# A decoder layer with experts: expert units of four rows, key search spread over the MLP, biases by DMA, row sums of the cross attention by a matmul with ones

## The chip, the cores and the metric

The kernel runs on one core of a Trainium2 chip. The metric is the time of one execution of the whole program on the device, in microseconds (us).

## The reference

The layer takes eight sequences of 512 tokens with 512 features, all in float32, and a context of 120 rows for each. It has three blocks, each with a residual and a layer norm behind it.

```python
# self attention: 16 heads of 32, rotary positions, causal mask
x = layernorm(x + softmax(rope(x @ Wq.T) @ rope(x @ Wk.T).T / 32 + mask) @ (x @ Wv.T) @ Wo.T + bo)
# cross attention to 120 context rows, masked where key index > query index
x = layernorm(x + softmax((x @ Wq2.T + bq) @ (c @ Wk2.T + bk).T * 32**-0.5, mask) @ (c @ Wv2.T + bv) @ Wo2.T + bo2)
# experts: for each token and each of 4 heads, two top-8 searches over 128 keys,
# top 8 of the 64 sums give 8 of 8192 experts, with softmax weights over the 8
w = silu(einsum(x, down_embed[idx])) * softmax(scores)
y = einsum(w, up_embed[idx]) + (silu(x @ Wg.T) * (x @ Wu.T)) @ Wd.T
x = layernorm(x + y)
```

So each token reads 32 expert rows, and a row of `table` is the down and the up embedding side by side, 1024 floats (4 KB).

## The kernel before

One batch is one sequence; the batches are a loop of eight. Tokens stand on the 128 partitions in four tiles (`TT`), features in four chunks (`CC`). Each engine has its own program, and semaphores order them; the order of the work on an engine is the order in which it is written.

**Stages of a batch.** START: Q and K projections (`project_qk`), the last `down` of the batch before, V, rotary positions on DVE (`rope_parts`, two products; `rope_sum`, which adds the half whose even and odd partitions SP's DMAs `swap`). Self attention: 16 units of four heads and one token tile: scores on PE (`S`), row maximum on DVE (`self_max`), exponentials with row sums on ACT (`self_exp`), transposes on PE, their copy on ACT, values on PE. After four units DVE inverts the sums (`invert_sums`), PE transposes the inverses (`spread_sums`), ACT copies them (`take_spread`) and DVE multiplies (`divide`). Then the output projection and the norms (`residual_norms`), whose residual already holds the bias that POOL has added to `xres` (L1331, L1337: four additions of 128x512 each). Cross attention: four units in the same form, each with its own inversion, spread and division; the exponentials are 16 ACT instructions a unit with an accumulator read behind each (L797). Then the output projection, norms, the query for the key search and the similarities.

**The MLP stage** has 16 chunks. For each PE runs `gate_up(k)` and `down(k-1)`, ACT the Silu of the gate, DVE the product `hidden(k)`. Gate buffers and hidden buffers are two each, so `gate_up(k)` waits for `hidden(k-2)`, and `down(k)` for `hidden(k)`. Beside the chunks, DVE runs the key search and the experts. In chunks 0 to 3 it does `route(b, k)`, the key search of one token tile, which ends in the indices. From chunk 4 on it does expert steps, nine or so a chunk (`MLP_STEPS`), each in front of `hidden(k)`.

**Experts.** A unit is one head of one token tile: eight rows for each token. POOL gathers a row for all 128 tokens by one indirect DMA (512 KB) into one of 16 slots of `rowsG` (`gather`, L1315), in pairs, and waits before each pair until the rows that the slots held have been added (`rows_used`). The first ten units (`WIDE`) are wide: two products of four rows with `x2` on DVE (`product`, L1081), the sum of each row on ACT by an accumulating copy (`expert_sums`, L740), Silu for eight (`expert_silu`), the weighting on DVE (`weigh`), and eight additions of a weighted up row into `y3` (`add_row`, L1117). The order of a unit q on DVE is: the two products of unit q+1, the weighting of q, the eight additions of q (`wide_step`, 11 steps). The other six units are narrow: DVE makes the dot products itself (18 steps).

Nine units run in the MLP stage of their own batch; the other seven are deferred into the next batch, where lists say how many steps stand at each place: `START`, `BESIDE_SELF`, `BESIDE_OUT`, `BESIDE_CROSS`, `BESIDE_LAST`. POOL's program follows the same lists for the gathers. After the last batch a short tail does the seven units with PE for the additions.

## Time and profile before

| | |
|---|---|
| time, median of 3 runs | 3942.07 us (3933.58 to 3950.62) |
| time of the profiled execution | 3943.4 us |
| its span, first to last instruction | 3941.7 us |
| mean granted TensorE clock | 0.891 of full speed |
| busy: PE, DVE, ACT, POOL | 3108.7, 2573.2, 1438.4, 1185.9 us |
| DMA | 762.39 MB, 193 GB/s on average |
| chain that ended last | DVE 32%, PE 25%, DMA 16%, issue 14%, ACT 6%, POOL 6% |

Busy time is an average over stages with different limits, and a busy PE is not PE at its peak. The chain is followed back from the last instruction through whatever released each step; "issue" is time in which an engine waited for nothing that the profile shows.

### The profile page before, as it was taken

Reading aid. Unit: us, or ns where it says so; the run is one execution under the profiler, and the core shown is the slowest. Engines: PE = TensorE matmul, PEld = TensorE weight load, DVE = VectorE, ACT = ScalarE, POOL = GpSimd, SP = SyncE. Lnnn points to the kernel's source line nnn. Section 1 sums busy time; section 2 is a strip of 40 time slices with the busy share of each in tenths; the row PEclk is TensorE's granted clock in tenths of the full one; section 3 lists DMA queues with packets and bytes.
Section 4 is the critical chain, followed back from the end, with each engine's and each line's share of the span. In section 5 each row is a group of like instructions: output and inputs, shape, how many; then the busy total and the mean of one; then the engine's idle time right before and its main releaser. Section 6 shows DMA issues by size and latency. Waiting matters only on the chain.

```text
span 3941.7 us, 47809 instructions
## 1 busy us (share of the span) xinstructions
PE 3108.7 (79%) x14384; PEld 1621.7 (41%) x14384; DVE 2573.2 (65%) x5477; ACT 1438.4 (36%) x4520; POOL 1185.9 (30%) x1125
## 2 busy tenths in 40 slices
PE   8897778967889679876789768896788967889654
PEld 4552345423553235532355324552345423553221
DVE  3475667846687567865678557784667856687543
ACT  4522254322642225432352324522254322642221
POOL 1014422244123442234321333214422234123332
PEclk9998898978989889998899889898899978999777
DMA  3136744567346773366554665446753567346653
GB/s 121 51 143 247 271 164 136 201 235 282 118 144 240 259 251 130 135 249 245 212 166 166 219 253 201 148 155 240 264 177 133 201 233 281 123 144 240 218 203 139
DMA packets 214264, 762.39 MB, mean 193 GB/s; under 512 B 25424, under 2 KB 26832, under 8 KB 211920
## 3 DMA queue, kind: packets, MB, share of 16 engines
q0 software_dynamic: 150016, 545.33, 39.1%
q1 hardware_dynamic: 63952, 213.55, 15.2%
q8 instruction: 132, 2.16, 0.2%
q14 instruction: 164, 1.34, 0.1%
HBM read 733.61 MB, written 8.39 MB: 188 GB/s over the span
## 4 chain that ended last, share of the span: by engine, by line
DVE 32%; PE 25%; DMA 16%; issue 14%; ACT 6%; POOL 6%; SPq 1%; DVEq 0%; POOLq 0%; ACTq 0%
DMA rowsG<-table_dram,idx 13%; DVE y L1117 13%; POOL rowsG L1315 6%; PE S L405 5%; PE T L495 4%; PE M L397 4%; DVE rowsG L1081 4%; ACT vp L797 3%; DMA swapped<-sined 3%; DVE top1i L1036 2%; PE S L451 2%; PE T L397 2%; ACT vp L788 2%; DVE top L1034 1%; PE S L471 1%
## 5 line engine op out<-in xcount | busy, mean ns | idle before, releaser
L1315 POOL DMA_INDIRECT rowsG<-table_dram,idx x1024 | 1071.8, 1047 | 2143.9 <-DVE y L1117 1502.7
L620 PE MATMUL S<-ring,qT 128*128 128x512 f32 x1024 | 603.2, 744 | 451.9 <-DVE qT L1182 451.9
L1081 DVE TENSOR_TENSOR rowsG<-rowsG,x 128x2048 f32<-128x2048 f32 x172 | 392.8, 2291 | 744.6 <-DMA rowsG<-table_dram,idx 744.4
L740 ACT ACTIVATE rowsG<-rowsG 128x512 f32<-128x512 f32 x688 | 423.8, 617 | 1010.0 <-DVE rowsG L1081 1009.4
L1117 DVE SCALAR_TENSOR_TENSOR y<-rowsG,gall,y 128x512 f32<-128x512 f32 x944 | 744.7, 789 | 27.0
L620 PEld LDWEIGHTS S<-ring,qT 128*128 128x128 f32 x1024 | 240.5, 243 | 803.6 <-DVE qT L1182 451.5
L609 PE MATMUL T<-actT,ring 128*128 128x512 f32 x1024 | 450.7, 593 | 0.0
L495 PE MATMUL T<-identf,vp 128*128 128x128 f32 (+1 forms) x1792 | 294.0, 305 | 164.7 <-ACT vp L788 93.2
L731 ACT ACTIVATE pT<-T 128x512 f32<-128x512 f32 (+3 forms) x512 | 264.9, 558 | 213.4 <-PE T L495 213.1
L495 PEld LDWEIGHTS T<-identf,vp 128*128 128x128 f32 (+1 forms) x1792 | 222.7, 155 | 243.3 <-issue 203.2
L788 ACT ACTIVATE vp<-S,nmax 128x256 f32<-128x256 f32 (+3 forms) x512 | 262.9, 535 | 111.6 <-DVE nmax L959 111.5
L959 DVE TENSOR_REDUCE nmax<-S 128x2 f32<-128x1024 f32 (+3 forms) x256 | 199.1, 819 | 154.5 <-PE S L454 154.5
L609 PEld LDWEIGHTS T<-actT,ring 128*128 128x128 f32 x1024 | 194.0, 190 | 243.1 <-issue 242.2
L1089 DVE CUSTOM_DVE_ANT_0 rowsG<-rowsG,x 128x512 f32<-128x512 f32 x336 | 218.0, 690 | 22.4 <-issue 20.8
L609 PE MATMUL M<-actT,ring 128*128 128x512 f32 x512 | 230.2, 592 | 0.0
L609 PE MATMUL O<-actT,ring 128*128 128x512 f32 x512 | 230.2, 592 | 0.0
L797 ACT ACTIVATE vp<-S,nmax 128x120 f32<-128x120 f32 x512 | 175.8, 411 | 15.2 <-DVE nmax L965 15.2
L405 PE MATMUL S<-ring,xT 128*128 128x512 f32 x384 | 180.2, 624 | 0.0
L397 PE MATMUL M<-xT,ring 128*128 128x512 f32 x320 | 156.2, 611 | 4.3 <-issue 4.3
L397 PE MATMUL T<-actT,ring 128*128 128x128 f32 (+1 forms) x768 | 124.9, 316 | 34.2 <-ACT actT L731 27.9
L609 PEld LDWEIGHTS O<-actT,ring 128*128 128x128 f32 x512 | 97.3, 190 | 123.2 <-issue 123.2
L609 PEld LDWEIGHTS M<-actT,ring 128*128 128x128 f32 x512 | 97.3, 190 | 122.5 <-issue 122.5
(152 smaller groups left out, 3741.6 us busy)
## 6 DMA issues: line engine op xcount, KB each, us to landing
ring<-pieces_dram SPq DMA_DIRECT2D x336, 512.0 KB, 5.0
swapped<-sined SPq DMA_DIRECT2D x128, 128.0 KB, 3.1
rowsG<-table_dram,idx POOLq DMA_INDIRECT x1024, 6.4
xT<-x_feat_dram SPq DMA_DIRECT2D x8, 1024.0 KB, 6.6
xres<-x_tok_dram SPq DMA_DIRECT2D x8, 1024.0 KB, 8.7
out_dram<-y POOLq DMA_DIRECT2D x32, 256.0 KB, 3.6
ctxT<-ctx_feat_dram SPq DMA_DIRECT2D x8, 240.0 KB, 8.6
bo_all<-rows_dram SPq DMA_DIRECT2D x2, 256.0 KB, 5.6
```

Of the source, the lines that this page charges most:

```text
L397: last = mm(dst[:, columns], lhsT=w[:, c, (j % 2) * P:(j % 2 + 1) * P], rhs=rhs[:, c, columns], start=(c == 0), stop=(c == CC - 1))
L405: last = mm(dst.rearrange("p (s f) -> p s f", s=2), lhsT=lhs[:, c, columns], rhs=w[:, c], start=(c == 0), stop=(c == CC - 1))
L495: last = nc.tensor.transpose(T[0:size, bank, dst:dst + P], prob[:, hh, k * size:(k + 1) * size], identf[:, :])
L609: last = mm(gu_banks[k % 2][side], lhsT=w[:, c, (k % 2) * P:(k % 2 + 1) * P], rhs=actT[:, c, :], start=(c == 0), stop=(c == CC - 1))
L620: last = mm(accs[t], lhsT=hid[k % 2][:, t * P:(t + 1) * P], rhs=w, start=(k == 0), stop=(k == CHUNKS - 1))
L731: return nc.scalar.activation(dst, src, ACT.Identity, bias=bias, scale=scale)
L740: last = nc.scalar.activation(row, row, ACT.Identity, accum_out=dots[:, t, h * TOPK + e:h * TOPK + e + 1])
L788: last = nc.scalar.activation(prob[:, hh, 0:width], S[:, hh, 0:width], ACT.Exp, bias=nmax[:, u % 2, hh:hh + 1], accum_out=rsum[:, g % 2, t ...
L797: last = nc.scalar.activation(prob[:, hh, t * LKV:(t + 1) * LKV], S[:, hh, t * LKV:(t + 1) * LKV], ACT.Exp, bias=nmax[:, u % 2, hh * TT + ...
L1081: v.tensor_tensor(rows_, rows_, bc(x2[:, t, :], 1, [P, TOPK // 2, D]), ALU.mult).then_inc(prod_ready, 1)
L1117: ins = v.scalar_tensor_tensor(out=y3[:, t, :], in0=rowsG[:, g % SLOTS, D:EROW], scalar=gall[:, t, column:column + 1], in1=base, op0=ALU.m ...
L1315: g.indirect_dma_start(out=rowsG[:, n % SLOTS, :], out_offset=None, in_=table, in_offset=bass.IndirectOffsetOnAxis(ap=idx[:, t, e:e + 1], ...
```

## The change

Six edits, all in one:

1. **Units of four rows.** A wide unit has two halves of four rows with their own product, sums, Silu and weighting (`weigh_half`). The order on DVE is now: the product of the following half, the four additions of this half, the weighting of the following half (12 steps for eight rows). In the tail too the Silu and the weighting go by halves.
2. **Key search spread.** `route` runs in chunks 0, 1, 5 and 9 instead of 0 to 3; the softmax weights are made for two tiles at a time (chunks 2 and 10, with two Exp instructions on ACT in chunks 1 and 9). Expert steps begin in chunk 2. Chunks with a search in them have no steps, the others six to ten.
3. **Places.** The deferred steps are 120 instead of 119, and stand elsewhere: START 24 (28 before), beside self 39 (26), beside the output projection 8 (10), beside cross 30 (38), last 19 (17).
4. **Biases by DMA.** POOL issues one accumulating DMA for all four tiles of `xres` instead of four additions, twice a batch; the second waits until all four tiles have been transposed, and the norms wait for the whole DMA.
5. **Row sums of the cross attention.** The exponentials run without an accumulator. PE multiplies the transposed exponentials with a tile of ones (`cross_sums`), which gives the sums already spread; DVE takes the reciprocal of 128x512 from PSUM in `divide`. Inversion, transposes and ACT's copy of the spread fall away in the cross attention.
6. **Rotary sums.** `rope_sum(0)` comes behind `add_mlp`. `rope_sum(2)`, which stood before the first unit, and its like (first unit of a group) now stand in a group's second unit, and `rope_sum(2g+3)` in its fourth instead of its third.

```diff
-WIDE_STEPS = TOPK + 3
+HALF = TOPK // 2
+WIDE_STEPS = 2 * (HALF + 2)
-MLP_STEPS = [4, 8] + [9] * 8 + [8, 7]
+ROUTES = (0, 1, 5, 9)
+WEIGHTS_AT = (2, 10)
+MLP_STEPS = [0, 0, 6, 10, 10, 0, 10, 10, 10, 0, 10, 10, 10, 10, 8, 4]
-START = (4, 3, 0, 7, 7, 5, 2)
-BESIDE_SELF = (2, 1, 2, 1, 2, 1, 2, 1, 2, 1, 2, 1, 3, 2, 2, 1)
-BESIDE_OUT = (2, 3, 2, 3)
-BESIDE_CROSS = (8, 0, 5, 5, 5, 5, 5, 5)
-BESIDE_LAST = (3, 3, 3, 8)
+START = (4, 3, 2, 5, 5, 4, 1)
+BESIDE_SELF = (3, 2, 2, 2) * 3 + (4, 3, 3, 2)
+BESIDE_OUT = (2, 2, 2, 2)
+BESIDE_CROSS = (6, 0, 4, 4, 4, 4, 4, 4)
+BESIDE_LAST = (3, 3, 3, 10)
...
+            def cross_sums(b, u):
...
+                for hh in range(GROUP):
+                    last = mm(M[HD * hh:HD * (hh + 1), :], lhsT=ones[0:LKV, :], rhs=pT[0:LKV, hh, :], start=True, stop=True)
+                last.then_inc(spread_done, 1)
...
                         last = nc.scalar.activation(prob[:, hh, t * LKV:(t + 1) * LKV], S[:, hh, t * LKV:(t + 1) * LKV],
-                                                    ACT.Exp, bias=nmax[:, u % 2, hh * TT + t:hh * TT + t + 1],
-                                                    accum_out=rsum[:, g % 2, t, hh:hh + 1])
+                                                    ACT.Exp, bias=nmax[:, u % 2, hh * TT + t:hh * TT + t + 1])
...
                 dve.wait_ge(pv_done, at(b, UNITS, u))
+                if n >= CC:
+                    dve.wait_ge(spread_done, at(b, SPREADS, n + 1))
+                    v.reciprocal(rinvs[:, :], M[:, :]).then_inc(spread_ready, 1)
...
+            def weigh_half(b, q, half):
+
+                t, h = divmod(q, EH)
+                part = slice(h * TOPK + half * HALF, h * TOPK + (half + 1) * HALF)
+                dve.wait_ge(silu_ready, at(b, SILUS, 2 * q + half + 1))
+                link(v.tensor_tensor(gall[:, t, part], act_out[:, t, part], soft[:, t, part], ALU.mult))
...
             def wide_step(b, q, s):
-                if s < 2 and q + 1 < WIDE:
-                    product(b, q + 1, s)
-                elif s < 2:
-                    dot(b, q + 1, s)
-                elif s == 2:
-                    weigh(b, q, True)
+                half, s = divmod(s, HALF + 2)
+                following = 2 * q + half + 1
+                if s == 0 and following < 2 * WIDE:
+                    product(b, following // 2, following % 2)
+                elif s == 0:
+                    dot(b, WIDE, 0)
+                elif s <= HALF:
+                    add_row(b, q, half * HALF + s - 1)
+                elif following < 2 * WIDE:
+                    weigh_half(b, following // 2, following % 2)
                 else:
-                    add_row(b, q, s - 3)
+                    dot(b, WIDE, 1)
...
                 rope_parts(b, 1)
-                rope_sum(b, 0)
                 beside(2)
                 if not first:
                     add_mlp(b - 1, rows_left(deferred_steps(3)[0]))
+                rope_sum(b, 0)
                 rope_sum(b, 1)
...
                     if i == 0 and g > 0:
                         divide(b, g - 1)
-                        if g < CC - 1:
-                            rope_sum(b, 2 * g + 2)
                     if i == 1 and g < CC - 1:
                         rope_parts(b, 2 * g + 3)
-                    if i == 2 and g < CC - 1:
+                        rope_sum(b, 2 * g + 2)
+                    if i == 3 and g < CC - 1:
                         rope_sum(b, 2 * g + 3)
...
                 for k in range(CHUNKS):
-                    if k < TT:
-                        route(b, k)
-                    if k == TT:
+                    if k in ROUTES:
+                        route(b, ROUTES.index(k))
+                    if k == WEIGHTS_AT[0]:
                         product(b, 0, 0)
-                        product(b, 0, 1)
-                        route_weights(b)
-                    if k >= TT:
-                        for n in mlp_steps(k):
-                            expert_step(b, n)
+                    if k in WEIGHTS_AT:
+                        route_weights(b, WEIGHTS_AT.index(k))
+                    if k == WEIGHTS_AT[0]:
+                        weigh_half(b, 0, 0)
+                    for n in mlp_steps(k):
+                        expert_step(b, n)
                     hidden(b, k)
...
+            def add_bias(bias, done):
+
+                pool.sem_inc(pool_gate, 1)
+                pool.dma_start(xres[:, :, :], bias[:, :].unsqueeze(1).to_broadcast([P, TT, D]),
+                               accum_op=ALU.add).then_inc(done, 16)
...
                 pool.wait_ge(x_in, at(b, 16, 16))
-                for t in range(TT):
-                    g.tensor_tensor(xres[:, t, :], xres[:, t, :], bo_all[:, :], ALU.add).then_inc(xb_ready, 1)
+                add_bias(bo_all, xb_ready)
...
-                for t in range(TT):
-                    pool.wait_ge(xt_done, at(b, 2 * TT, t + 1))
-                    g.tensor_tensor(xres[:, t, :], xres[:, t, :], bo2_all[:, :], ALU.add).then_inc(xb2_ready, 1)
+                pool.wait_ge(xt_done, at(b, 2 * TT, TT))
+                add_bias(bo2_all, xb2_ready)
```

## Rows read from the trace of the kernel before

**Rows 1.** Timeline of PE, one batch: start, duration, engine, line, operation, tiles, count, idle before.

```profile
1417.87 7.03 PE L397 MATMUL T<-xT,ring 128*128 128x512 f32 x16
...
1651.71 7.13 PE L609 MATMUL T<-actT,ring 128*128 128x512 f32 x16
...
1668.98 7.03 PE L609 MATMUL T<-actT,ring 128*128 128x512 f32 x16
...
1679.28 3.60 PE L609 MATMUL O<-actT,ring 128*128 128x512 f32 x8
...
1891.33 7.03 PE L397 MATMUL T<-xT,ring 128*128 128x512 f32 x16
```

**Rows 2.** Windows of that batch: busy us of each engine, granted clock, DMA share, GB/s.

```profile
1418.00:1449.00 31.00, 27.97 (x69) 12.07 (x71) 23.29 (x44) 3.66 (x6) 19.07 (x18) 1.00 0.85 280
...
1460.00:1538.00 78.00, 68.95 (x707) 41.48 (x708) 54.38 (x100) 57.81 (x180) 9.98 (x10) 0.96 0.37 126
...
1569.00:1617.00 48.00, 36.17 (x282) 24.02 (x281) 39.19 (x84) 35.01 (x154) 14.16 (x14) 0.82 0.50 176
...
1652.00:1700.00 48.00, 48.00 (x113) 21.21 (x113) 45.08 (x186) 10.04 (x17) 16.76 (x17) 1.00 0.63 246
1700.00:1891.50 191.50, 132.37 (x266) 55.76 (x265) 104.09 (x115) 56.92 (x175) 71.07 (x68) 0.85 0.68 241
```

**Rows 3.** Timeline of DVE in the MLP stage of that batch.

```profile
1672.28 0.69 DVE L1182 TENSOR_TENSOR qT<-qT,M 128x512 f32<-128x512 f32 x1
...
1683.72 0.69 DVE L1182 TENSOR_TENSOR qT<-qT,T 128x512 f32<-128x512 f32 x1
...
1741.36 2.29 DVE L1081 TENSOR_TENSOR rowsG<-rowsG,x 128x2048 f32<-128x2048 f32 x1 [7.58 <-DMA rowsG<-table_dram,idx]
...
1762.80 2.29 DVE L1081 TENSOR_TENSOR rowsG<-rowsG,x 128x2048 f32<-128x2048 f32 x1 [5.57 <-DMA rowsG<-table_dram,idx]
```

**Rows 4.** Instructions by line: busy us, mean ns of one, idle before and its releasers.

```profile
L1315 POOL DMA_INDIRECT rowsG<-table_dram,idx x1024 | 1071.8, 1047 | 2143.9 <-DVE y L1117 1502.7 <-issue 412.4 <-DVE idx L1061 159.8
L1117 DVE SCALAR_TENSOR_TENSOR y<-rowsG,gall,y 128x512 f32<-128x512 f32 x944 | 744.7, 789 | 27.0
...
L1081 DVE TENSOR_TENSOR rowsG<-rowsG,x 128x2048 f32<-128x2048 f32 x172 | 392.8, 2291 | 744.6 <-DMA rowsG<-table_dram,idx 744.4
...
L797 ACT ACTIVATION_READ_ACCUMULATOR vp<-S,nmax 128x1 f32 x512 | 132.5, 259 | 0.0
...
L973 DVE RECIPROCAL rinv<-rsum 128x16 f32<-128x16 f32 x64 | 15.9, 249 | 38.2 <-ACT vp L788 19.5 <-ACT vp L797 17.9
...
L1102 DVE RECIPROCAL act_out<-act_out 128x8 f32<-128x8 f32 x42 | 8.5, 203 | 1.5
```

**Rows 5.** Timeline of POOL in the MLP stage.

```profile
1661.88 1.07 POOL L1315 DMA_INDIRECT rowsG<-table_dram,idx  x1 [9.38 <-DVE idx L1061]
...
1708.74 0.99 POOL L1315 DMA_INDIRECT rowsG<-table_dram,idx  x1 [26.04 <-DVE y L1117]
```

**Rows 6.** Windows of 10 us within the first MLP chunks.

```profile
1670.00:1680.00 10.00, 10.00 (x25) 4.40 (x24) 9.38 (x42) 0.60 (x1) 7.70 (x8) 1.00 1.02 409
1680.00:1690.00 10.00, 10.00 (x24) 4.37 (x23) 9.35 (x40) 1.88 (x2) 2.27 (x2) 1.00 1.03 417
```

**Rows 7.** Timelines of POOL, DVE and PE in the START of that batch.

```profile
1425.25 4.93 POOL L1331 TENSOR_TENSOR xres<-xres,bo_all 128x512 f32<-128x512 f32 x4
1426.57 4.95 DVE L1117 SCALAR_TENSOR_TENSOR y<-rowsG,gall,y 128x512 f32<-128x512 f32 x2
...
1449.71 0.45 PE L454 MATMUL S<-maskh,identh 128*128 128x128 f16 x4
...
1460.01 0.69 DVE L953 TENSOR_TENSOR qT<-qT,swapped 128x512 f32<-128x512 f32 x1 [4.02 <-DMA swapped<-sined]
```

**Rows 8.** The page's DMA issues: KB each, median us to landing.

```profile
rowsG<-table_dram,idx POOLq DMA_INDIRECT x1024, 6.4
...
xres<-x_tok_dram SPq DMA_DIRECT2D x8, 1024.0 KB, 8.7
```

More of the change, by code:

```diff
@@ L96, in mlp_steps @@
 def mlp_steps(k):
-    first = sum(MLP_STEPS[:k - TT])
-    return range(first, first + MLP_STEPS[k - TT])
+    first = sum(MLP_STEPS[:k])
+    return range(first, first + MLP_STEPS[k])
 def unit_of(n):
@@ L112, in rows_left @@
     q, s = unit_of(n)
-    done = s - 3 if q < WIDE else s - TOPK - 2
-    return q * TOPK + max(0, done) // 2 * 2
+    if q < WIDE:
+        half, s = divmod(s, HALF + 2)
+        return q * TOPK + half * HALF + min(HALF, max(0, s - 1)) // 2 * 2
+    return q * TOPK + max(0, s - TOPK - 2) // 2 * 2
 def deferred_rows(place):
@@ L737, in expert_sums @@
                 act.wait_ge(prod_ready, at(b, 2 * WIDE, 2 * q + half + 1))
-                for e in range(half * TOPK // 2, (half + 1) * TOPK // 2):
+                for e in range(half * HALF, (half + 1) * HALF):
                     row = rowsG[:, (q * TOPK + e) % SLOTS, 0:D]
@@ L909, in _ @@
                 batch(b, False)
[L910 to L913 removed]
+            for h in range(2 * NOW_UNITS + 1, 2 * EUNITS):
+                expert_sums(NB - 1, h // 2, h % 2)
+                expert_silu(NB - 1, h // 2, h % 2)
         @block.vector
@@ L1277, in _ @@
                 batch(b, False)
-            for half in range(2):
-                product(NB - 1, WIDE, half)
+            for h in range(2 * NOW_UNITS + 1, 2 * NOW_UNITS + 4):
+                product(NB - 1, h // 2, h % 2)
             add_mlp(NB - 1, NOW)
@@ L1285, in _ @@
                         product(NB - 1, q + 1, half)
-                weigh(NB - 1, q, True)
+                for half in range(2):
+                    if q > NOW_UNITS or half > 0:
+                        weigh_half(NB - 1, q, half)
                 if q >= NOW_UNITS + 2:
```

110 lines of the change are left out of this document (52 added, 58 removed).

## Prediction, made before the changed kernel ran

> **What bounds the kernel now.** I read the windows of one steady batch first, then the PE and DVE timelines of its longest stage, then the waits, and the START last. Durations are those of one profiled execution. A batch takes 473.5 us from one first Q projection to the next (1417.87 to 1891.33), and the kernel is eight of these chained. Half of a batch is the MLP: `gate_up(0)` starts at 1651.71 and the next batch's Q projection follows at 1891.33, 239.6 us [rows 1]. PE needs 10.3 us a chunk there when nothing holds it (1668.98 to 1679.28, with gate and up of one chunk 6.9 and a `down` 3.4), so 16 gate/ups and the 15 `down`s before the next projection would take 161 us [rows 1]. The other 78 us are waiting: the windows show PE busy throughout the first 48 us and 132 of the next 191.5 us, at a granted clock of 0.85 [rows 2].
>
> The reader sees why in the DVE timeline: a product of 2.29 us comes after a wait of 7.58 us for gathered rows, and the next unit's first product, again after 5.57 us, comes 21.4 us after this one's (1741.36, 1762.80) [rows 3]. It is a loop of latencies. Sixteen slots are two units of eight rows; unit q+1's products stand ahead of unit q's additions, and its rows were asked for only while unit q-1 was added. So a unit costs additions, issue, landing, product in series. The totals say the same of both ends: POOL waits 1502.7 us for additions, DVE 744.4 us for rows [rows 4]. Before that POOL is simply stopped: it issues 16 gathers from 1661.88 at some 1.3 us each, and the next at 1708.74 after 26.04 us idle [rows 5], because the loop does not begin before the fourth key search is done. DMA is not full: share 0.68 at 241 GB/s in the window with the loop [rows 2], but 409 and 417 GB/s over two 10 us windows with gathers and weights together [rows 6].
>
> **Part 1: the MLP.** After the edit a unit is four rows: product of half h+1, four additions of h, weighting of h+1. Sixteen slots are now four halves, so the rows of h+1 were asked for while h-3 was added, two full halves before they are wanted. That is two times the DVE work of a half: a product 2.2, four additions at 0.79, weighting 0.2, sum 5.6 us [rows 3, 4], so over 11 us of grace against a median landing of 6.4 us [rows 8]. Latency leaves the loop; what is left is throughput, and three engines have to be counted.
>
> DVE: a key search with its hidden product takes 11.4 us (1672.28 to 1683.72) [rows 3]. A ten-step chunk is 1.67 halves, 9.3 us, and 0.7 for the hidden product: 10.0 us. Chunk 2 has the first product, a weighting that waits for ACT (about 2.6 us) and six steps: 12.5 us. So DVE ends chunk 0 at about 1662.5 (two steps more stand before the MLP now, 1.4 us), then 1674, 1686.5, 1706.5 after chunk 4, 1718 after the search in 5, 1748 after 8, 1759.5 after 9, 1800 after 13 and 1813 at the end. PE, at 10.3 us a chunk and never ahead of DVE, reaches the next Q projection at 1815 instead of 1891.3: **-76 us**, with no wait for rows or ACT. POOL issues at 1.3 us a gather, 5.2 a half, below DVE's 5.6; and since the first additions now come at about 1682, its 26 us pause goes.
>
> DMA: by the last product 76 gathers of 0.524 MB and 18 weight pieces of 0.524 MB must have landed, 49.3 MB from 1662 on. At 409 GB/s [rows 6] that is 121 us, hidden; at the 280 GB/s of the START window, which ran at share 0.85 [rows 2], it is 176 us, rows at 1838, about 12 us of product, additions and chunk behind them, so 1850 and only -41 us. A ten-step chunk wants 3.5 MB of rows and 0.79 MB of weights, 416 GB/s; the searches in chunks 5 and 9, which consume nothing, are where DMA catches up. The rate nearest in kind is that of the MLP's own windows, so I take most of the gain: **-63 us**, with 13 left for weightings that wait for ACT (four sums and a Silu take about as long as four additions), for late rows, and for xT and the first weights of the next batch, which have 24 us instead of 56 before they are wanted. The added Exp, its table loads and three small DVE operations fall into the search chunks, where ACT waits anyway.
>
> **Part 2: the START.** The bias additions on POOL take 4.93 us, and the two DVE additions beside them, which should take 1.6 us, take 4.95 [rows 7]. The second `rope_parts`, the swap and all of the START come behind them. At 1460.01 DVE then ends a 4.02 us wait for the swapped halves of `rope_sum(2)` and only after that addition takes the first maximum, though PE had the first scores by 1450.2 [rows 7]. The change takes the additions off POOL (about 3.4 us back), moves `rope_sum(2)` into the first group (4.0 and 0.7), and takes six steps out of places 3 to 6 (4.5 us at 0.75, a little under an addition). That is over 12 us; the scores bound it at 10.5 (1460.7 against 1450.2) unless they come earlier too. Against it stand two accumulating DMAs of 1 MB, which no row prices: the cheapest is an xres load of 1 MB, 8.7 us to land [rows 8], off the path; the dearest is twice that on a stage where DMA is already at share 0.85, so nothing gained. Results are wanted only at the norms, about 100 and 50 us later. I take **-9 us**, bounds 0 and -12.
>
> **Part 3: self attention.** 13 more steps, 9.8 us of DVE at 0.75, into 78 us where DVE is busy 54.4 [rows 2]: 5.9 us idle in each of four groups, against up to 3.0 us added. One place is tight: `rope_sum(2g+3)` now comes in the group's last unit, just ahead of the scores that need it. **+2 us**, bounds 0 and +10 (all exposed).
>
> **Part 4: cross attention.** ACT loses 64 accumulator reads a batch (259 ns each, so at most 4.1 us a unit; they overlap the next exponential, so I take about a third) and a copy a unit: some 1.9 us a unit off ACT's chain [rows 4]. PE gets four 512-wide matmuls of few columns for four transposes, less than the 3.6 us that eight full records take [rows 1], on a PE with 12 us to spare there [rows 2]. DVE gets a reciprocal over 128x512 in place of one over 128x16 with a copy (0.7 us together). No such reciprocal stands in the trace. Like any 512-wide operation it would take 0.7 us; but 8 elements take 203 ns and 16 take 249 ns, 5.75 ns an element, which gives 3.1 us [rows 4]. The slope is of the same operation, so I take 3.1. DVE's cross stage is 39.2 us busy of 48 [rows 2]; 12.4 come, 2.8 of inversions and 8 steps (6.0) go: 42.8 us, and DVE becomes its bound. **+2 us**, bounds -7 (at 0.7 us, ACT's gain shows) and +6 (also the last reciprocal on the way to the output projection).
>
> The Trainium skill, "VectorE: DVE Perf Modes", section on the 8-slice pipeline, says that reciprocal is an iterative divide with a repeat count of 8; read as eight cycles of 0.96 GHz for each element that is an estimate of 4.3 us, 1.2 us more a unit, and the whole sum would be some 38 us higher, about 3451 us. The two rows give 5.5 cycles, and the sum goes by them.
>
> **The rest.** Two steps fewer around the output projection and two more before the key search: **+1 us**. The last 141 us (DVE without a next batch) keep their form: 0.
>
> **Sum.** Seven batches with deferred steps: -63 -9 +2 +2 +1 = -67, 469 us; the first batch has no deferred work: -63 +2, 61 us. 530 us off the profiled execution's 3943.4 us (span 3941.7) is 3413 us. The median of the runs, 3942.07 us, is practically the same base.
>
> **Rivals.**
> (a) *DMA bounds the MLP.* Rates near 280 to 300 GB/s, -41 to -50 us a batch there: 3943 - 8 x 45 - 35 = about 3550 us. For it: share 0.85 gave only 280 GB/s in the START, and the demand of 416 is above every sustained rate of the profile. Against it: 409 and 417 GB/s in the MLP itself. The Trainium skill, "DMA: Bandwidth & Descriptors", Specifications, has about 358 GB/s as a core's share of HBM; both windows exceed it here, and by that figure 49.3 MB would take an estimated 138 us, still under PE's 161.
> (b) *Everything fits*, -76 and the scores earlier: 3943 - 8 x 74 - 80 + 10 = about 3280 us. For it: grace of 11 us against 6.4.
> (c) *The loop doesn't lose its latency*: a product still stands ahead of additions in DVE's order, so one late gather stops it; if each half waits 3 us still, 18 halves eat 54 of the 76 us: 3943 - 8 x 22 - 40 = about 3730 us. Against it: there is twice the depth.
> (d) *Slower: the bias DMA blocks the gathers.* It stands in POOL's software queue ahead of deferred gathers, and if an accumulating 1 MB holds that queue, all deferred DVE steps behind it stall, in the START and in the cross attention. It decides when the two together hold DVE for more than 76 us a batch (530 us over seven), 38 us each against 8.7 us for a plain load; at 45 us each the kernel would be at 3413 + 7 x 90 = 4043 us. Nothing in the profile points there but that it shows no accumulating DMA at all.
>
> **How the numbers follow.** Forecast 0.50, (a) 0.22, (b) 0.13, (c) 0.09, (d) 0.04, and 0.02 for no change (gains and exposed steps cancelling). A measurement of this kernel tells about 0.5% (20 us) from no change. Faster: 0.94, same 0.02, slower 0.04. The range 3310 to 3590 us holds the forecast, most of (a) and the near part of (b); it leaves out (c), (d) and the far end of (b). All my bounds at once would give 3195 and 3720.
>
> **What would show it.** Right: the batch period falls to about 407 us; the MLP from `gate_up(0)` to the next Q projection takes 175 to 180 us with PE's clock near full; DVE's wait for rows and POOL's wait for additions fall to under a third; POOL has no pause after its 16th gather; 32 reciprocals of about 3.1 us; the first maximum follows the first scores within 2 us. Wrong: chunks of 13 us with DMA share near 1 (a); DVE waits of 3 us at each product with POOL idle (c); long waits of START steps for rows behind the bias DMA (d); a cross stage that grows by more than 6 us, or self units held by DVE.

## The result and the profile after

The changed kernel took 3401.44 us (median of 4 runs, 3396.59 to 3402.47) against 3938.8 us for the kernel before beside it: a ratio of 0.863, 95% interval 0.861 to 0.865. The profiled execution has a span of 3399.8 us, 541.9 less than before, at a mean granted clock of 0.956 (0.891 before).

PE is the engine of the matmuls, DVE that of vector operations, ACT that of activations; POOL issues the gathers and SP the other loads. The stages are read from PE's timeline, as in [rows 1]. One batch after: first Q projection, first scores, first transposes, `gate_up(0)`, next Q projection.

```profile
1216.87 7.03 PE L404 MATMUL T<-xT,ring 128*128 128x512 f32 x16
...
1246.86 2.09 PE L458 MATMUL S<-kT,qT 32*128 32x512 f32 x8 [2.36 <-ACT vp L747]
...
1253.02 1.09 PE L502 MATMUL T<-identf,vp 128*128 128x128 f32 x8 [1.44 <-ACT vp L805]
...
1441.94 7.13 PE L625 MATMUL T<-actT,ring 128*128 128x512 f32 x16
...
1622.70 7.03 PE L404 MATMUL T<-xT,ring 128*128 128x512 f32 x16
```

The batch takes 405.8 us (1216.87 to 1622.70), the MLP 180.8 us of it. With the same marks in every batch, the means of batches 1 to 6 are (us; self attention is counted from its first transposes to the projection of the context's keys, cross attention from its first scores to the transposes of the normed rows behind its output projection; the first batch, which has no deferred steps, in brackets):

| stage | before | after | predicted difference | difference |
|---|---|---|---|---|
| first Q projection to first scores | 30.1 | 29.9 | 0 | -0.2 |
| first scores to first transposes | 14.9 | 6.2 | -9 | -8.7 |
| self attention | 77.1 | 74.2 | +2 | -2.9 |
| cross attention | 59.3 (59.6) | 61.2 (52.4) | +2 (+2) | +1.9 (-7.2) |
| MLP to next Q projection | 237.8 | 180.8 | -63 | -57.0 |
| the stretches between these | 54.5 | 54.4 | +1 | -0.1 |
| period | 473.7 | 406.8 | -67 | -66.9 |

DVE takes the first row maximum of that batch 0.7 us after PE has masked the first scores (1249.49).

```profile
1248.88 0.61 PE L461 MATMUL S<-maskh,identh 128*128 128x128 f16 x4
...
1250.19 2.35 DVE L971 TENSOR_REDUCE nmax<-S 128x2 f32<-128x1024 f32 x2
```

Windows of the batch shown, in the columns of [rows 2]: START, self attention, cross attention, MLP.

```profile
1217.00:1247.00 30.00, 27.64 (x69) 12.01 (x67) 20.79 (x42) 6.42 (x15) 10.19 (x10) 0.99 0.94 316
1253.10:1326.40 73.30, 67.57 (x707) 40.46 (x708) 60.07 (x116) 55.92 (x176) 17.85 (x18) 1.00 0.47 160
1357.60:1418.80 61.20, 47.30 (x318) 24.62 (x318) 53.80 (x93) 26.84 (x85) 8.07 (x8) 0.89 0.36 103
1442.00:1622.70 180.70, 167.61 (x378) 72.79 (x377) 148.05 (x318) 69.75 (x196) 119.42 (x91) 0.97 0.86 327
```

PE, which stood for long stretches of this stage [rows 2], is now busy in 167.6 of the 180.7 us of the MLP, at a clock of 0.97, and DMA's share is 0.86. By line, against [rows 4]:

```profile
L1338 POOL DMA_INDIRECT rowsG<-table_dram,idx x1024 | 1293.3, 1263 | 1343.6 <-DVE y L1137 747.9 <-issue 377.7 <-DVE idx L1075 151.7
L1137 DVE SCALAR_TENSOR_TENSOR y<-rowsG,gall,y 128x512 f32<-128x512 f32 x944 | 708.6, 751 | 22.7
L1096 DVE TENSOR_TENSOR rowsG<-rowsG,x 128x2048 f32<-128x2048 f32 x172 | 394.4, 2293 | 260.3 <-DMA rowsG<-table_dram,idx 221.3 <-issue 33.1 <-DVE gall L1113 3.7
...
L994 DVE RECIPROCAL rinvs<-M 128x512 f32<-128x512 f32 x32 | 107.3, 3355 | 17.1 <-PE O L530 16.9
```

DVE's waits for rows fell from 744.4 to 221.3 us, POOL's for additions from 1502.7 to 747.9. The reciprocal that no row of before priced takes 3.36 us (3.1 forecast). One line went the wrong way: a gather's issue takes 1263 ns where it took 1047. The timelines of POOL and of DVE in the MLP show how.

```profile
1471.19 0.99 POOL L1338 DMA_INDIRECT rowsG<-table_dram,idx  x1 [0.30 <-issue]
1472.48 2.47 POOL L1338 DMA_INDIRECT rowsG<-table_dram,idx  x1 [0.30 <-issue]
...
1478.29 2.85 POOL L1338 DMA_INDIRECT rowsG<-table_dram,idx  x1 [0.30 <-issue]
...
1514.20 1.49 POOL L1338 DMA_INDIRECT rowsG<-table_dram,idx  x1 [11.00 <-DVE y L1137]
```

```profile
1471.80 2.29 DVE L1096 TENSOR_TENSOR rowsG<-rowsG,x 128x2048 f32<-128x2048 f32 x1
...
1477.99 2.29 DVE L1096 TENSOR_TENSOR rowsG<-rowsG,x 128x2048 f32<-128x2048 f32 x1
```

The two products end at 1474.09 and 1480.28, and the issues that began inside them end at 1474.95 and 1481.14, both 0.86 us behind a product's end. An issue beside neither product nor additions takes 0.99 us. In the whole program 155 of the 1024 issues begin inside a product; they take 2.38 us on average and end 0.84 to 0.90 us behind it, but for six that began within 0.03 us of its start. In the kernel before none of the 1024 began inside a product. The Trainium skill, "SBUF — State Buffer", section "SBUF: two separate sides", says that a DVE operation with two SBUF inputs and a GpSimd operation that reads SBUF exclude one another for the whole of the instruction that began first; if a gather's issue counts as such an operation, these four rows agree where the product began first. Where the issue began first they do not: the one at 1471.19 ran 0.38 us into the product of 1471.80, which took its 2.29 us all the same.

What POOL waits for in this MLP (us, times, longest):

```profile
POOL rowsG L1338 <- DVE y L1137: 27.4, 8, 11.0
POOL rowsG L1338 <- issue: 24.1, 79, 0.3
```

Of the 27.4 us, 21.4 are the two pauses behind the searches of chunks 5 and 9 (11.00 at 1514.20 above, 10.39 at 1559.02). Otherwise POOL issues one gather after another: 88 in this stretch, mean 1340 ns. A half unit of four costs POOL 4 x (1.34 + 0.30) = 6.6 us, and DVE 5.6 us by the prediction's sum; PE, at the prediction's 10.3 us a chunk and 1.67 halves a chunk, goes on by one half in 6.2 us.

### The profile page after: what moved, and what is told of

Same layout as the page of the kernel before. It is cut to its first block, busy times and chain, and to the rows that moved or that the text cites. A ratio compares the mean times of both kernels' runs of the same rounds, so it can differ in the third digit from the quotient of the medians.

```text
span 3399.8 us, 47781 instructions
## 1 busy us (share of the span) xinstructions
PE 2981.0 (88%) x14512; PEld 1543.1 (45%) x14512; DVE 2615.3 (77%) x5556; ACT 1418.3 (42%) x4086; POOL 1348.3 (40%) x1077
## 3 DMA queue, kind: packets, MB, share of 16 engines
q14 instruction: 164, 1.34, 0.1%
## 4 chain that ended last, share of the span: by engine, by line
PE 36%; DVE 28%; issue 14%; DMA 13%; ACT 4%; POOL 4%; SPq 0%; DVEq 0%; POOLq 0%; ACTq 0%
DMA rowsG<-table_dram,idx 10%; DVE y L1137 9%; PE S L412 6%; PE M L404 5%; PE T L404 4%; POOL rowsG L1338 4%; PE T L502 4%; DVE rowsG L1096 3%; DVE rinvs L994 3%; PE S L458 3%; DMA swapped<-sined 2%; PE S L636 2%; ACT vp L805 2%; DVE rowsG L1104 2%; DVE top1i L1050 2%
## 5 line engine op out<-in xcount | busy, mean ns | idle before, releaser
L1338 POOL DMA_INDIRECT rowsG<-table_dram,idx x1024 | 1293.3, 1263 | 1343.6 <-DVE y L1137 747.9
L1137 DVE SCALAR_TENSOR_TENSOR y<-rowsG,gall,y 128x512 f32<-128x512 f32 x944 | 708.6, 751 | 22.7
L1096 DVE TENSOR_TENSOR rowsG<-rowsG,x 128x2048 f32<-128x2048 f32 x172 | 394.4, 2293 | 260.3 <-DMA rowsG<-table_dram,idx 221.3
L636 PE MATMUL S<-ring,qT 128*128 128x512 f32 x1024 | 498.3, 633 | 98.4 <-DVE qT L1206 98.3
L636 PEld LDWEIGHTS S<-ring,qT 128*128 128x128 f32 x1024 | 202.9, 202 | 380.9 <-issue 256.1
L502 PE MATMUL T<-identf,vp 128*128 128x128 f32 (+1 forms) x1792 | 273.7, 290 | 73.2 <-ACT vp L813 35.3
L502 PEld LDWEIGHTS T<-identf,vp 128*128 128x128 f32 (+1 forms) x1792 | 204.3, 146 | 153.8 <-issue 116.9
L1345 POOL DMA_DIRECT2D out_dram<-y x32 | 18.5, 580 | 430.0 <-DVE y L1022 427.0
L747 ACT ACTIVATE actT<-S 128x512 f32<-128x512 f32 x56 | 32.5, 596 | 334.8 <-PE S L576 334.8
## 6 DMA issues: line engine op xcount, KB each, us to landing
xres<-bo_all POOLq DMA_DIRECT2D x16, 1024.0 KB, 11.5
xres<-x_tok_dram SPq DMA_DIRECT2D x8, 1024.0 KB, 11.9
```

The source lines that it names most:

```text
L502: last = nc.tensor.transpose(T[0:size, bank, dst:dst + P], prob[:, hh, k * size:(k + 1) * size], identf[:, :])
L636: last = mm(accs[t], lhsT=hid[k % 2][:, t * P:(t + 1) * P], rhs=w, start=(k == 0), stop=(k == CHUNKS - 1))
L747: return nc.scalar.activation(dst, src, ACT.Identity, bias=bias, scale=scale)
L1096: v.tensor_tensor(rows_, rows_, bc(x2[:, t, :], 1, [P, HALF, D]), ALU.mult).then_inc(prod_ready, 1)
L1137: ins = v.scalar_tensor_tensor(out=y3[:, t, :], in0=rowsG[:, g % SLOTS, D:EROW], scalar=gall[:, t, column:column + 1], in1=base, op0=ALU.m ...
L1338: g.indirect_dma_start(out=rowsG[:, n % SLOTS, :], out_offset=None, in_=table, in_offset=bass.IndirectOffsetOnAxis(ap=idx[:, t, e:e + 1], ...
```

## The experiments

All are edits of the changed kernel; ratios are to the kernel before, beside the changed kernel's 0.863 (0.861 to 0.865). Stage times are of one profiled execution of each kernel. Where an edit leaves a stage alone, its mean differs all the same: 178.9 to 180.8 us for the MLP, with the changed kernel's own the highest, and 60.7 to 61.2 for the cross attention. Smaller differences than these are not told.

**Units of eight rows, the rest kept.**

```diff
-                half, s = divmod(s, HALF + 2)
-                following = 2 * q + half + 1
-                if s == 0 and following < 2 * WIDE:
-                    product(b, following // 2, following % 2)
+                if s < 2 and q + 1 < WIDE:
+                    product(b, q + 1, s)
...
+                elif s < TOPK + 2:
+                    add_row(b, q, s - 2)
+                elif q + 1 < WIDE:
+                    weigh_half(b, q + 1, s - TOPK - 2)
```

> The loop's expert units are whole units of eight rows again (two products, eight additions, two weighings as twelve steps; gathers of eight rows become free together), while the search stays spread over chunks 0, 1, 5 and 9 and the first unit still starts early. Theory (the 57 us that the MLP lost are the latency of the loop gather, product, sums, SiLU, weighing, addition, which half units hide): the MLP goes from 181 us back to 210 to 230, the period from 407 to about 440 to 455, the time to about 3640 to 3800 us. Rival (the gain is the spread search, which took POOL's pause away, and the half units give little): MLP 181 to 190 us, time 3400 to 3470 us.

4027.38 us, ratio 1.021 (1.018 to 1.025): about 2% slower than the kernel before. MLP 259.6 us (mean of batches 1 to 6), 79 us more than with half units, and outside both forecasts; START, self and cross attention keep their gains. The MLP of one batch, windows and DVE's wait:

```profile
1670.90:1929.40 258.50, 182.18 (x380) 77.62 (x376) 151.85 (x321) 72.40 (x205) 97.86 (x91) 0.85 0.64 231
```

```profile
DVE rowsG L1094 <- DMA rowsG<-table_dram,idx: 93.1, 19, 10.0
```

DVE is as busy as with halves (151.9 and 148.1 us), PE's clock falls from 0.97 to 0.85, and 93 us go to waits for rows at a DMA share of 0.64. That is latency, as the prediction said.

**Searches first, with half units.**

```diff
-ROUTES = (0, 1, 5, 9)
-WEIGHTS_AT = (2, 10)
-MLP_STEPS = [0, 0, 6, 10, 10, 0, 10, 10, 10, 0, 10, 10, 10, 10, 8, 4]
+ROUTES = (0, 1, 2, 3)
+WEIGHTS_AT = (4, 5)
+MLP_STEPS = [0, 0, 0, 0, 6, 10, 10, 10, 10, 10, 10, 10, 10, 10, 8, 4]
```

> Half units as in the changed kernel, but all four searches lie in chunks 0 to 3 of the MLP, the weights in 4 and 5, and the steps of the expert units follow from chunk 4 on at ten a chunk. Theory (the spread of the searches gives part of the gain, because rows 17 and later can be gathered only when the second half of the buffers is free, and the same bytes have to come in the shorter stretch that is left): the MLP grows by 15 to 25 us, the time to about 3520 to 3600 us. Rival (the sum of DVE's work is the same and the order does not matter once units are halves): MLP within 3 us, time within 25 us of 3401.

3404.71 us, ratio 0.863 (0.861 to 0.866), MLP 180.3 us: the theory fell, the rival holds. POOL's pause behind its 16th gather is back, and its waits in the whole MLP are:

```profile
1493.13 0.99 POOL L1338 DMA_INDIRECT rowsG<-table_dram,idx  x1 [22.89 <-DVE y L1137]
```

```profile
POOL rowsG L1338 <- DVE y L1137: 29.7, 9, 22.9
```

29.7 us in place of 27.4: spreading the searches did not remove POOL's pause, it cut it in two (11.0 and 10.4 us, above).

**Both undone: eight rows, searches first.** The two edits above together.

> Units of eight rows as in the run with eight rows, and the searches in chunks 0 to 3 as in the run with the searches first: the whole of the MLP's part undone but the first unit's earlier start, the rest of the change kept. If the two parts were independent, MLP 260 to 262 us as with eight rows alone, time about 4030. Theory (the spread search costs whole units more than it gives them, since a search of 11 us now stands in the middle of a loop that is bound by its own latency; with the searches first the loop is that of the kernel before): MLP 235 to 242 us as before, period about 460 to 466, time 3840 to 3880 us.

3934.28 us, ratio 0.997 (0.995 to 0.998), MLP 248.9 us, period 474.7: between the two forecasts. With whole units a search in the middle of the loop costs 11 us (259.6 against 248.9), with halves nothing. The 11 us that are left to the 237.8 of the kernel before are not settled; the order within a unit differs (there the weighting of a unit stood behind the products of the following one, here ahead of them).

**Bias additions on POOL again.**

```diff
-                add_bias(bo_all, xb_ready)
+                for t in range(TT):
+                    g.tensor_tensor(xres[:, t, :], xres[:, t, :], bo_all[:, :], ALU.add).then_inc(xb_ready, 1)
```

> Only the two bias additions are put back on POOL, as four tensor additions each; all else is the changed kernel. Theory (of the 9 us that the start lost, 3.4 were DVE's additions held up beside POOL's): the stretch from the first scores to the first transposes grows from 6.2 to about 9 to 10 us in batches 1 to 7, and the time by 20 to 30 us, to about 3425 us. Rival (the order of the steps alone gave the gain, POOL's additions lie beside other work): within 5 us of 3401.

3395.46 us, ratio 0.860 (0.858 to 0.863), not told from the changed kernel. DVE is held up as before: three additions beside POOL's four in this kernel's START, and three in the changed kernel's, both from DVE's timeline.

```profile
1216.46 5.12 DVE L1137 SCALAR_TENSOR_TENSOR y<-rowsG,gall,y 128x512 f32<-128x512 f32 x3
```

```profile
1223.26 2.32 DVE L1137 SCALAR_TENSOR_TENSOR y<-rowsG,gall,y 128x512 f32<-128x512 f32 x3
```

The 2.8 us are lost and nobody waits for them: scores come 29.5 us after the first projection, the transposes 6.2 us later, as without them.

**The start's order of before.**

```diff
-START = (4, 3, 2, 5, 5, 4, 1)
-BESIDE_SELF = (3, 2, 2, 2) * 3 + (4, 3, 3, 2)
+START = (4, 3, 0, 7, 7, 5, 2)
+BESIDE_SELF = (2, 2, 2, 2) * 3 + (3, 3, 3, 2)
...
                 beside(6)
+                rope_sum(b, 2)
                 for u in range(SELF_UNITS):
```

`rope_sum(0)`, `rope_sum(2g+2)` and `rope_sum(2g+3)` go back to their old places too.

> The start's order is that of the kernel before: the first three sums of the rotation stand where they stood, 28 steps of the expert units stand ahead of the first row maximum and not 24; the biases still come by DMA, and the MLP and the cross attention are the changed kernel's. Theory (the order alone took the 9 us from the start, the bias additions nothing of it, since POOL's additions in the run with them back cost nothing): from the first scores to the first transposes 12 to 15 us in place of 6.2, self attention within 2 us of 74, time 40 to 70 us more, about 3440 to 3470. Rival (both were needed, or the gain of the order depends on the faster MLP): below 9 us in that stretch, time within 20 us of 3401.

3498.86 us, ratio 0.887 (0.885 to 0.889). From the scores to the transposes 13.4 us in place of 6.2, as the theory has it; self attention 74.9. DVE's timeline ahead of the first maximum:

```profile
1285.41 0.69 DVE L965 TENSOR_TENSOR qT<-qT,swapped 128x512 f32<-128x512 f32 x1 [5.55 <-DMA swapped<-sined]
1286.02 2.35 DVE L971 TENSOR_REDUCE nmax<-S 128x2 f32<-128x1024 f32 x2
```

The first scores stood ready at 1277. The time is 29 us above the forecast's upper end, because the scores too come 4.5 us later (34.4 after the first projection, not 29.9). The trace shows the wait that makes them late. `rope_sum(0)`, which stands ahead of `add_mlp` again, waits for its swapped halves, and PE's V projection, which needs the bank that `add_mlp` reads, waits behind both. The same sum in the kernel before, with the same order, hardly waited:

```profile
1260.72 0.69 DVE L965 TENSOR_TENSOR qT<-qT,swapped 128x512 f32<-128x512 f32 x1 [8.89 <-DMA swapped<-sined]
...
1262.06 10.11 PE L412 MATMUL S<-ring,xT 128*128 128x512 f32 x16 [4.34 <-DVE y L1198]
```

```profile
1433.69 0.69 DVE L953 TENSOR_TENSOR qT<-qT,swapped 128x512 f32<-128x512 f32 x1 [0.18 <-DMA swapped<-sined]
```

PE's wait is 3.6 to 4.5 us in every batch from 1 to 7. What makes the swapped halves late (20.4 us after the first projection, where the kernel before had them at 15.8) was not tried by itself; the bias transfer and the faster MLP both differ from the kernel before.

**Row sums by ACT again.**

```diff
-                                                    ACT.Exp, bias=nmax[:, u % 2, hh * TT + t:hh * TT + t + 1])
+                                                    ACT.Exp, bias=nmax[:, u % 2, hh * TT + t:hh * TT + t + 1],
+                                                    accum_out=rsum[:, (u - SELF_UNITS) % 2, t, hh:hh + 1])
...
-                if n >= CC:
-                    dve.wait_ge(spread_done, at(b, SPREADS, n + 1))
-                    v.reciprocal(rinvs[:, :], M[:, :]).then_inc(spread_ready, 1)
```

Inversion, transposes and the copy of the spread return with it; the places of the steps stay.

> The cross attention's row sums come from ACT's accumulators again, inverted on 16 elements and spread by PE through ACT's M, as in the kernel before; all else is the changed kernel. Theory (in batches 1 to 7 the cross attention is bound by DVE, on which each 128x512 reciprocal lies 3.36 us long; in batch 0, which has no deferred steps of the MLP, by ACT): cross attention 61 to 56 or 57 us in batches 1 to 7 and 52 to 59 us in batch 0, time 25 us less, about 3376. Rival (ACT and PE are the bound there and the reciprocals lie in DVE's slack): cross attention 64 to 68 us, time 20 to 50 us more.

3395.42 us, ratio 0.860 (0.858 to 0.863), not told from the changed kernel. In batches 1 to 6 the cross attention is 59.6 us, 1.6 less, a third of what the theory asked for; in the first batch, which has no deferred steps, 60.5 and not 52.4. The first batch's cross attention, in this kernel and in the changed one:

```profile
149.20:209.70 60.50, 48.38 (x304) 28.98 (x297) 21.56 (x42) 34.06 (x151) 0.00 (x0) 0.83 0.16 33
```

```profile
148.50:200.90 52.40, 44.33 (x318) 23.01 (x318) 31.73 (x38) 26.26 (x83) 0.00 (x0) 0.97 0.19 40
```

Both forecasts missed. Without steps on DVE the whole exchange (accumulator reads, inversions, transposes and copies against the ones matmul and the reciprocal) gives 8 us; where 53.8 us of DVE stand in the 61.2 of a later batch, it costs 1.6 us. That the reciprocals on DVE are what takes the 8 us back there is argued from these windows, not tried by itself. Over the eight batches this part of the change gained nothing that the time can tell.

**The reciprocal ahead of DVE's wait for the products with V.**

```diff
-                dve.wait_ge(pv_done, at(b, UNITS, u))
                 if n >= CC:
+                    dve.wait_ge(attn_ready, at(b, SPREADS, n))
                     dve.wait_ge(spread_done, at(b, SPREADS, n + 1))
                     v.reciprocal(rinvs[:, :], M[:, :]).then_inc(spread_ready, 1)
+                dve.wait_ge(pv_done, at(b, UNITS, u))
```

> In the cross attention the reciprocal of the row sums stands ahead of DVE's wait for the products with V, not behind it; all else is the changed kernel. Theory (DVE sets the pace of the cross attention, and 17 us in all of its idle time lie ahead of these reciprocals, waiting for PE): cross attention 61 to 59 or 60 us, time 5 to 17 us less, 3384 to 3396. Rival (the reciprocal then waits for PE's sums instead, or PE's order sets the pace): cross attention within 0.5 us of 61, time within 5 us of 3401.

3394.65 us, ratio 0.860 (0.858 to 0.861), not told apart by the time; cross attention 60.6 us in every one of batches 1 to 7, 0.6 less than the mean before the edit, and 49.2 in the first batch, not 52.4. The theory asked for 59 to 60 us and the rival for 60.5 to 61.5, so the stage speaks for the rival; the time (7 us less) lies in the theory's range but is not told from nothing. The early reciprocal is worth little in batches 1 to 7, and which theory holds is open.

**The inverse on ACT.**

```diff
+                nc.scalar.activation(rinvs[:, :], M[:, :], ACT.Ln).then_inc(ln_ready, 1)
+                act.wait_ge(ln_ready, at(b, CC, n - CC + 1))
+                nc.scalar.activation(rinvs[:, :], rinvs[:, :], ACT.Exp, scale=-1.0).then_inc(spread_ready, 1)
...
-                    v.reciprocal(rinvs[:, :], M[:, :]).then_inc(spread_ready, 1)
```

> In the cross attention the spread row sums are inverted on ACT, as the exponential of minus the logarithm in two 128x512 instructions, not by DVE's reciprocal of 3.36 us; all else is the changed kernel. Theory (DVE sets the pace of the cross attention in batches 1 to 7, ACT has room: busy in 29 of its 61 us): cross attention 61 to 52 to 57 us, time 30 to 65 us less. Rival (the chain scores, row maximum, exponential, transposes, products sets it, and ACT is a part of that chain, so that two more instructions there lengthen it): cross attention 61 to 66 us, time 0 to 40 us more.

3428.28 us, ratio 0.868 (0.866 to 0.870), cross attention 65.1 us. The rows by line show that it put more on ACT than two exponentials:

```profile
L828 ACT ACT_TABLE_LOAD x32 | 41.1, 1283 | 0.6
L830 ACT ACT_TABLE_LOAD x32 | 41.1, 1283 | 0.6
```

The rival's figures came true (61 to 66 us, 0 to 40 us more), but not for its reason alone: each inverse loads ACT's tables twice, 2.57 us beside 1.2 us of work. So the run says that ACT is a part of the chain, but does not decide whether DVE alone sets its pace.

**The next batch's residual and context loaded later.** The two loads move behind `swap(b, 1)` on SP's queue, and the bias transfer behind the gathers of START and of the first four units of self attention.

```diff
-                sp.dma_start(xres[:, :, :], x_tok[b]).then_inc(x_in, 16)
...
                 swap(b, 0)
                 swap(b, 1)
+                if earlier(b):
+                    sp.wait_ge(y_ready, at(b, 2 * TT, 0))
+                sp.dma_start(xres[:, :, :], x_tok[b]).then_inc(x_in, 16)
```

> The loads of the next batch's residual input and context, and the bias transfer that goes with them, are issued later: behind the first two swaps on SP's queue, and on POOL behind the gathers of the first self attention group. Theory (the 17 us that DVE still waits for rows in the MLP are transfers at the DMA's ceiling of 400 to 417 GB/s, the last and longest of them beside the next batch's loads): the MLP goes from 181 us to 175 to 177, the time to about 3360 to 3375 us. Rival (PE, busy in 168 of the 181 us, bounds the MLP already, and DVE's waits lie in its slack): MLP 179 to 181, time within 12 us of 3401.

3370.39 us, ratio 0.854 (0.851 to 0.856): the time the theory gave, from an MLP of 177.8 us, a little above its 175 to 177. The MLP's 3.0 us a batch make some 24 of the 31 us; most of the rest, which the theory did not name, falls in the START of the first batch (33.1 us in the changed kernel, 28.4 here), whose loads moved too. In 32 us near the MLP's end a gather lands 11.7 us after its issue in the changed kernel (window 1580 to 1612) and 8.2 here (1560 to 1592), DMA issues of those windows:

```profile
rowsG<-table_dram,idx POOLq DMA_INDIRECT x17, 11.7
```

```profile
rowsG<-table_dram,idx POOLq DMA_INDIRECT x19, 8.2
```

**Products of one row each.**

```diff
-                rows_ = rowsG[:, first:first + HALF, 0:D]
-                v.tensor_tensor(rows_, rows_, bc(x2[:, t, :], 1, [P, HALF, D]), ALU.mult).then_inc(prod_ready, 1)
+                for slot in range(first, first + HALF):
+                    last = v.tensor_tensor(rowsG[:, slot, 0:D], rowsG[:, slot, 0:D], x2[:, t, :], ALU.mult)
+                last.then_inc(prod_ready, 1)
```

> Each product of four rows by x is four DVE instructions of 512 elements in place of one of 2048; all else is the changed kernel. Theory A (a gather's issue on POOL that meets a product of 2.29 us waits for its end, so shorter products give shorter issues; POOL's issues, 118 us of the MLP's 181, then bound the loop): the mean issue goes from 1.26 us back to 1.05 to 1.10, and the MLP to 175 to 178, the time to 3350 to 3375. Theory B (the issues get shorter, but PE or the DMA engines bound the MLP): mean issue 1.05 to 1.15, MLP 180 to 184, time 3395 to 3430 for the 0.2 to 0.3 us that each product costs DVE more. Rival (the issue does not depend on the length of the product): mean issue 1.2 to 1.3 us.

3374.27 us, ratio 0.855 (0.853 to 0.857), MLP 177.2 us: theory A. By line, and the MLP's window:

```profile
L1339 POOL DMA_INDIRECT rowsG<-table_dram,idx x1024 | 1118.9, 1093 | 1483.3 <-DVE y L1138 874.6 <-issue 387.6 <-DVE idx L1075 151.7
```

```profile
1427.20:1603.80 176.60, 166.60 (x379) 71.69 (x377) 152.35 (x376) 69.86 (x196) 99.62 (x91) 0.98 0.86 337
```

The issue is back at 1093 ns, POOL's work in the MLP falls from 119.4 to 99.6 us; DVE does 4.3 us more there and the stage is still shorter.

**Both.**

> The later loads of the next batch and the split products together. Each alone took 27 to 31 us off. If they take away the same wait (the last gathers of the MLP beside the next batch's loads): MLP 176 us, time about 3365. If they are two causes (the DMA engines' ceiling, and POOL's issues held up by DVE's products): MLP 172 to 174 us, near the 166 to 168 us for which PE is busy there, time 3340 to 3350.

3339.41 us, ratio 0.846 (0.844 to 0.847): two causes, since the gains add up (31, 27 and together 62 us). MLP 174.5 us, a little above the 172 to 174 asked for. The window of one:

```profile
1411.30:1584.90 173.60, 164.98 (x381) 71.47 (x377) 152.44 (x376) 69.90 (x196) 99.24 (x91) 0.99 0.86 333
```

**All three that gained.**

> The three edits that gained, together: the next batch's loads later, the products split, and the reciprocal of the cross attention ahead of DVE's wait for the products with V. Theory (the early reciprocal is worth 0.6 us of cross attention a batch and no more, and that adds to the other two): cross attention 60.6 us, MLP 173 to 177 us, time 3330 to 3340. Rival (its 5 to 7 us are given back, since the batch's end is bound by the MLP of the batch before): within 3 us of the 3339 of the two without it.

3332.18 us, ratio 0.845 (0.844 to 0.847), MLP 173.8, cross attention 60.6 us. Not told from the 0.846 of the two: the cross attention was 60.7 without the early reciprocal, so no gain of it shows here. It beats both kernels: 69 us below the changed one.

## Why the prediction was right, and where its terms were off

**The MLP: mechanism right, size 6 us a batch off.** "It is a loop of latencies" is shown: with the rest kept, whole units give back 68 to 79 us, more than the 57 gained (11 of the 68 are the open difference to the kernel before). What was mis-sized is the 13 us that the sum left above its schedule without waits: they measured 19 (76 less 57). The step that failed is "POOL issues at 1.3 us a gather, 5.2 a half, below DVE's 5.6". Those 1.3 us are read from 1661.88 on [rows 5], where DVE ran key searches and no products, and in the whole kernel before no issue began inside a product. After the change 155 do, a half costs POOL 6.6 us, and POOL is slower than DVE. Splitting the products returns 3.6 us of MLP and 27 us of time. The other part was foreseen as "late rows" within the 13: beside the next batch's loads the last gathers land late, and moving these loads returns 3.0 us of MLP. The two together bring 6.3 us, about the size of the miss. The schedule without waits (-76, some 162 us) was not reached: at 173.6 us PE is busy in 165.

**The searches.** The prediction let the 26 us pause go and gave the searches in chunks 5 and 9 the part of letting DMA catch up. The pause did go from its place, but 21.4 us of it came back there, and with the searches first the time is the same. The edit gained nothing beside half units.

**DMA as the bound (rival a) and a loop that stays (rival c)** are refuted by the MLP of 181 us and by 17 us of DVE waits for rows in it; a DMA share near 1 stands only in its last 40 us. The bias DMA (rival d) takes 11.5 us to land, no wait of DVE names it, and the run with the additions back on POOL takes the same time. Everything fitting (rival b) was nearer than it looked: 3332 us against its 3280, after three more edits.

**START: -9 was right, its parts were not additive.** The three parts made 12, capped at 10.5. With the old order and places the stretch is 13.4 us, so these give 7.2 of the 8.7; the 3.4 us forecast for POOL's additions are real on DVE (2.8 measured) and lie off the path once the order is changed. What they cost under the old order no run took by itself.

**Self attention: +2 forecast, -2.9 measured.** The steps are hidden (DVE busy in 60 of 73 us). What the forecast left out is PE's clock, which the profile gives as a mean over its two levels (1.0 is 2.4 GHz, 0.5 is 1.2). Windows of self attention before the change, batches 5 and 3, and after it, batch 5:

```profile
2406.90:2487.70 80.80, 73.86 (x707) 44.10 (x708) 50.85 (x97) 56.25 (x176) 9.98 (x10) 0.90 0.32 104
```

```profile
1463.50:1538.00 74.50, 68.90 (x707) 41.41 (x708) 50.89 (x97) 56.18 (x176) 9.98 (x10) 0.98 0.34 113
```

```profile
2065.30:2139.90 74.60, 69.03 (x706) 41.30 (x707) 60.08 (x115) 55.93 (x176) 17.85 (x18) 0.98 0.45 158
```

At the same 0.98 the stage takes 74.5 us before and 74.6 after, so the added steps cost nothing; the difference goes with the clock. The same 707 matmuls take 73.9 us at 0.90, 68.9 at 0.98 and 67.6 at 1.00 after the change, and the stage is 80.8, 74.5 and 73.3 us long. What holds the clock lower before the change is open. PE came into this stage from a wait of 9.88 us ahead of the first transposes (batch 3), and now comes from one of 1.44. But the run with the old order of START has that wait again; the rows are of the kernel before and of that run:

```profile
1463.44 1.96 PE L495 MATMUL T<-identf,vp 128*128 128x128 f32 x8 [9.88 <-ACT vp L788]
```

```profile
1288.85 0.47 PE L502 MATMUL T<-identf,vp 128*128 128x128 f32 x1 [10.08 <-ACT vp L805]
```

Its self attention takes 74.9 us on average, 0.7 more than the changed kernel's and not the 77.1 of the kernel before. And batches 3 and 5 of the kernel before, with waits of 9.88 and 11.96, have clocks of 0.98 and 0.90. So the wait explains a small part at most.

**Cross attention: +2 was right for seven batches, and wrong for the first**, where the price of the reciprocal was charged to an engine with no deferred steps. At 3.36 us the term of 3.1 was good. The 39.2 us of 48 for DVE came from a window that left out the last 11 us of the stage: DVE was busy in 47.8 of its 58.9 us, so the same terms give 51.4 and not 42.8, and 53.8 of 61.2 were measured. The Trainium skill's "VectorE: DVE Perf Modes", section on the 8-slice pipeline, read as eight cycles an element, gave an estimate of 4.3 us, and the measurement decides against that reading: 3.36 us are 6.3 cycles of 0.96 GHz for each of 512 elements, overhead included.

**What was to show it.** The period is 406.8 for 407, the MLP 180.8 for 175 to 180, DVE's row waits 0.30 of before for under a third, and the first maximum begins 0.7 us after the first scores. POOL's waits for additions fell only to 0.50, but not for what the MLP does: in the seven MLPs that a next batch follows they fell from 831 to 182 us (0.22), most of what is left there being the pauses behind the searches. The other 566 us stand in the other stages (671 before), where the steps are spread out on purpose. That the sum came within 12 us is in part luck: 44 us too much gain in the eight MLPs (the last counted to the program's end) stand against 35 too little in self attention, 10 in cross attention and 11 in START and "the rest". And "all my bounds at once" come to some 3735 at the upper end by their own terms, not 3720; nothing else rests on that.

## What to carry to other kernels

When a loop's latency is to be hidden, price each engine's part of it as it will run beside the others' new work, not as it ran beside their old work: here an issue of 1.05 us became 1.26, and that decided which engine was the slower one in the loop. Moving a pause is not removing it; count what an engine waits over the whole stage. A cost that is plain on an engine (2.8 us on DVE beside POOL's additions) is worth nothing until that engine is on the path, and in START the parts, each priced alone, did not add up.

## What the runs showed of the hardware

A gather's issue on POOL that begins inside a DVE product of two SBUF operands ends some 0.86 us behind that product (149 of 155 in the changed kernel); an issue that begins first does not lengthen the product (2.29 us all the same). With products of 2.29 us the mean issue is 1263 ns; cut into four of 0.69 us, 1093 ns. With gathers, weights and the next batch's loads together the DMA held 406 to 411 GB/s for 30 us, and in 32 us around these a gather's landing took a median of 11.7 us, where it is 7.3 over the whole program.

```profile
1582.00:1592.00 10.00, 8.27 (x20) 3.40 (x19) 9.26 (x13) 6.06 (x19) 8.42 (x6) 1.00 1.02 406
1592.00:1602.00 10.00, 8.26 (x20) 3.37 (x18) 2.38 (x2) 0.05 (x1) 5.93 (x6) 1.00 1.03 411
1602.00:1612.00 10.00, 6.03 (x8) 2.55 (x9) 9.56 (x13) 6.02 (x19) 6.54 (x5) 0.66 1.02 408
```

An accumulating DMA of 1 MB from SBUF landed in a median of 11.5 us, beside 8.5 and 11.9 for the two plain loads of the same size (`xT` and `xres`). Alternating Ln and Exp on ACT cost a table load of 1283 ns each time.
